# Rounding two chunks ahead, and another order of VectorE's step, in the analysis stage of a four-layer convolution kernel

### What does this kernel compute?

```python
x = x + _L0_conv_ref(_gn(x), L0_conv_weights_real, L0_conv_weights_imag)  # rfft2, 16 x 16 modes, irfft2
x = x + _L1_conv_ref(_gn(x), L1_conv_coeff_real, L1_conv_coeff_imag, L1_conv_proj)  # rfftn, 32 x 32 modes
x = x + _L2_conv_ref(_gn(x), L2_conv_W, L2_conv_b)    # 3x3
x = x + _L3_conv_ref(_gn(x), L3_conv_weight)          # 5x5, reflected edges
```

### Which lines change?

ScalarE rounds two chunks up front, and then in step k rounds chunk k+2 where it rounded k+1. VectorE subtracts chunk 0 up front. In step k it then takes the statistics of chunk k, subtracts chunk k+1, and takes the row sums of chunk k-1; the order was subtraction of k, statistics of k, row sums of k-1. The addition of the spectrum of the image before moves from step 2 to step 1. No buffer and no amount of work changes.

```diff
             def image(b, first, with_next):
                 for k in range(NCH):
-                    if k + 1 < NCH:
-                        high(b, k + 1)
+                    if k + 2 < NCH:
+                        high(b, k + 2)
                     elif with_next:
-                        high(b + 1, 0)
+                        high(b + 1, k + 2 - NCH)
...
             high(0, 0)
+            high(0, 1)
             image(0, True, True)
...
-            def image(b, first):
+            def low(b, k):
+                dve.wait_ge(high_ready, b * NCH + (k + 1))
+                dve.wait_ge(pool_high_ready, b * NCH + (k + 1))
+                nc.vector.tensor_tensor(*(channels(v, 0, CH - POOL_CH) for v in (
+                    parts[k][:, 1], tile[k], parts[k][:, 0])), ALU.subtract).then_inc(low_ready, 1)
+
+            def statistics(b, k):
+                for g, n in recorded(k):
+                    for h in range(2):
+                        last = nc.vector.bn_stats(
+                            records[:, b, n, 2 * h:2 * h + 2, :].rearrange("p n t -> p (n t)"),
+                            tile[k][:, h, GROUP * g:GROUP * (g + 1), :].rearrange("p c x -> p (c x)"))
+                last.then_inc(records_ready, 1)
+
+            def image(b, first, with_next):
                 for k in range(NCH):
-                    dve.wait_ge(high_ready, b * NCH + (k + 1))
-                    dve.wait_ge(pool_high_ready, b * NCH + (k + 1))
-                    nc.vector.tensor_tensor(*(channels(v, 0, CH - POOL_CH) for v in (
-                        parts[k][:, 1], tile[k], parts[k][:, 0])), ALU.subtract).then_inc(low_ready, 1)
-                    for g, n in recorded(k):
...
-                    last.then_inc(records_ready, 1)
+                    statistics(b, k)
+                    if k + 1 < NCH:
+                        low(b, k + 1)
+                    elif with_next:
+                        low(b + 1, 0)
                     if k:
                         take_rows(b, k - 1)
                     elif not first:
                         take_rows(b - 1, NCH - 1)
-                    if k == 2 and not first:
+                    if k == 1 and not first:
                         add_spectrum(b - 1)
 
-            image(0, True)
-            with dve.Fori(1, B) as b:
-                image(b, False)
+            low(0, 0)
+            image(0, True, True)
+            with dve.Fori(1, B - 1) as b:
+                image(b, False, True)
+            image(B - 1, False, False)
             take_rows(B - 1, NCH - 1)
             add_spectrum(B - 1)
```

### What did one profiled run look like?

How to read it: one execution, slowest core, us unless ns; L and a number is a source line. 1 busy time by engine, 2 the same in 40 slices (tenths; PEclk the granted TensorE clock), 3 DMA queues, 4 the chain that set the end, 5 groups by cost and what they waited for, 6 DMA issues and landing times.

```text
span 4780.6 us, 211698 instructions
## 1 busy us (share of the span) xinstructions
PE 4500.5 (94%) x89932; PEld 3976.3 (83%) x89932; DVE 2903.9 (61%) x5021; ACT 3035.9 (64%) x5094; POOL 511.2 (11%) x840
## 2 busy tenths in 40 slices
PE   7888583799999999999999999999999999999999
PEld 6888461679898889898889888888888888888877
DVE  7888696565656565656565656555555555565531
ACT  7888463456666666666666666666666666666655
POOL 5555240000000000000000000000000000000000
PEclk8887655799999999999999999999999999999999
DMA  9888214132323232323223232323232323231312
GB/s 294 269 270 275 74 44 120 41 81 60 86 65 85 66 78 73 78 74 77 75 71 81 69 82 69 83 65 87 60 91 60 91 56 96 51 100 47 91 29 55
DMA packets 509855, 444.48 MB, mean 93 GB/s; under 512 B 104304, under 2 KB 506480, under 8 KB 508912
## 3 DMA queue, kind: packets, MB, share of 16 engines
q1 hardware_dynamic: 508976, 431.87, 32.9%
HBM read 289.11 MB, written 142.61 MB: 90 GB/s over the span
## 4 chain that ended last, share of the span: by engine, by line
PE 81%; DVE 1%; SPq 0%; issue 0%; DMA 0%; ACT 0%; DVEq 0%; ACTq 0%
PE bank L1193 77%; PE bank L1174 3%; PE bank L1163 1%; DVE x L1597 1%; DVE n L1607 0%; SPq L142 0%; SPq L1078 0%; DMA x<-x_in 0%; SPq L133 0%; PE bank L1254 0%; PE bank L1261 0%; ACT x L1492 0%; DMA spec_parts<-spectrum_dram 0%; ACT x L1478 0%; ACT x L1460 0%
## 5 line engine op out<-in xcount | busy, mean ns | idle before, releaser
L1193 PE MATMUL bank<-x,w 64*64 64x512 f16 x40320 | 2553.2, 378 | 1.5 <-ACT x L1478 1.3
L1193 PEld LDWEIGHTS bank<-x,w 64*64 64x64 f16 x40320 | 1870.4, 105 | 250.6 <-issue 26.8
L1597 DVE TENSOR_TENSOR x<-bank,x 64x256 f32<-64x256 f32 x2048 | 865.5, 423 | 745.6 <-PE bank L1174 712.0
L1492 ACT ACTIVATE x<-bank,const 64x256 f32<-64x256 f32 x1792 | 887.4, 495 | 622.8 <-PE bank L1193 604.5
L1193 PE MATMUL bank<-n,w 64*64 64x387 f16 x24768 | 1212.9, 326 | 0.5 <-ACT x L1460 0.5
L1193 PEld LDWEIGHTS bank<-n,w 64*64 64x64 f16 x24768 | 1037.3, 105 | 84.7 <-issue 2.6
L1174 PE MATMUL bank<-waves_sb,wave 64*64 64x256 f16 x7680 | 1107.5, 268 | 0.0
L1174 PEld LDWEIGHTS bank<-waves_sb,wave 64*64 64x64 f16 x7680 | 808.5, 190 | 22.0 <-issue 0.4
L1621 DVE BATCH_NORM_STATS2 records_early<-x x576 | 312.4, 555 | 518.9 <-ACT x L1466 322.5
L1442 ACT ACTIVATE n<-x,rstd_b 128x512 f16<-128x512 f32 (+1 forms) x512 | 369.9, 723 | 335.6 <-DVE x L1597 335.6
L1693 DVE SCALAR_TENSOR_TENSOR x<-x,rstd 128x520 f16<-128x520 f32 (+1 forms) x464 | 345.9, 749 | 178.9 <-ACT x L1478 167.2
(11 more groups left out here) (166 smaller groups left out, 3183.3 us busy)
## 6 DMA issues: line engine op xcount, KB each, us to landing
x_chunk<-x_in SPq DMA_DIRECT2D x128, 1024.0 KB, 7.7
x<-x_in SPq DMA_DIRECT2D x1024, 128.0 KB, 2.6
y_out<-x SPq DMA_DIRECT2D x1024, 128.0 KB, 2.2
spec_parts<-spectrum_dram SPq DMA_DIRECT2D x256, 32.0 KB
coeff<-coeff_r_in SPq DMA_DIRECT2D x8, 512.0 KB, 3.6
coeff<-coeff_i_in SPq DMA_DIRECT2D x8, 512.0 KB, 4.6
spectrum_dram<-spec SPq DMA_DIRECT2D x16, 256.0 KB, 3.3
spectrum_dram<-diagonal SPq DMA_DIRECT2D x16, 256.0 KB, 3.5
```

Source lines behind the costliest of these rows:

```text
L1193: return nc.tensor.matmul(out[halves(j), 0:rows * width], w[halves(r), wh, a, b, halves(j ^ (s & 1))], src[halves(r), row + a:row + a + ro ...
L1492: last = nc.scalar.activation(place[HALF * h:HALF * (h + 1), 2 * (s % 2):2 * (s % 2) + 2, xi:W:2], src[out_of, h], ACT.Identity, bias=cons ...
L1597: last = nc.vector.tensor_tensor(x2[u % 2][HALF * xi:HALF * (xi + 1), h:ROWS:2, :], bank[4 + u % 2][half, :].rearrange("p (j w) -> p j w", ...
```

### How long did it take before?

| what | before |
|---|---|
| time, median of three (range) | 4782.51 us (4780.56 to 4785.73) |
| profiled execution: its own time, its span | 4782.43 us, 4780.6 us |
| 200 to 300 us: TensorE, VectorE, ScalarE, GpSimd busy | 87.71, 86.17, 84.17, 58.05 us |
| the same stretch: share of the DMA engines, GB/s, granted TensorE clock | 0.85, 270, 0.82 |
| two column passes seven images apart begin at | 272.82 and 488.68 us |
| 100 to 440 us: mean of VectorE's row sums (L391, two a chunk), of a record (L402) | 680 ns, 675 ns |

### What happened to the run time?

The edit hardly moved the run time (-0.23%).

The changed kernel takes 4771.7 us (4769.26 to 4775.16) against 4782.31 us (4779.47 to 4785.73): a ratio of 0.9977, 95% interval 0.9969 to 0.9985. It is 10.6 us faster; 26 had been forecast. The time lies inside the forecast range of 4742 to 4775 us, near its upper end.

The account below looks back on a forecast made before the run. TensorE's waits for the subtraction and the load chain through ScalarE were taken to bound an image: 30.84 to 28.8 us. Fifteen images at 2.0 us less save 30, the start returns about 4: 4756.5 us, range 4742 to 4775.

Parts of the forecast that it names:

- The wait that goes: TensorE's wait for VectorE's subtraction, 1.26 us at a step, about 3.4 us an image mostly this, should stop.
- The price in loads: ScalarE rounds chunk k+2 before squaring chunk k, delaying reloads of 8.40 us; chunk 2 lands about 1.1 us after ScalarE asks.
- Its sum of 28.8 us an image: Chain from one column pass's end through load, rounding, squares, copies, sums and column pass: 28.8 us, against 30.84 before.
- the column pass at 4.14 us: TensorE's column pass, last compute term of an image's chain, was taken to last 4.14 us, as in the profile before.
- The start: At the analysis stage's start, the first reload waits for chunk 2 to land, giving back about 4 us.
- The way to slower: Loads pace ScalarE every second step, plus part of a column pass: about 31.7 us an image, 4796 us; slower chance 0.07.

### Why was the prediction right in direction and too large?

An image has four row passes on TensorE, one for each chunk, and a column pass, which needs the row sums of all four chunks.

**Main cause of what was measured.** The new order of VectorE takes TensorE's wait away from the row passes, and that is the gain. But one wait of some 1.7 us an image comes up in front of the column pass, TensorE's granted clock falls from 1.00 to 0.50 in this wait or just behind it, and the column pass takes 5.41 us in the mean instead of the 4.14 of before. With eight matmuls put into that wait, whose result is not used and which keep the clock at 1.00, each pass takes 4.18 us and the kernel comes to 24.2 us under the one before instead of 10.6.

**The wait that goes: right.** The prediction said that TensorE would stop waiting for the subtraction. The four row passes, 5.8 us each with a wait of some 1.2 us between them before, mostly run as one of 22.78 us after. With VectorE's order changed and ScalarE's rounding left as it was, the kernel takes 4747.15 us, 36.9 under the one before.

**The price in loads: right in kind.** The prediction said that a load issued only after the rounding and the squares would land about 1.1 us after ScalarE asks for it. Between 100 and 440 us ScalarE stands 13 times for a load, 1.6 us in the mean (20.5/13). In the image around 250 to 282 us the load is issued at 254.18 and used at 262.61 us, 8.43 us later, after ScalarE has stood 1.92 us. The chain that the prediction followed (load, rounding, squares, row copies, row sums, column pass) is the one that sets an image there: from the end of a column pass to the next issue 7.7 us (7.5 in the prediction, though the terms that it names add up to 7.8), the load 8.4, rounding 2.7, squares 3.1, copies 1.1, sums 1.3, and the column pass. Its sum of 28.8 us an image is close to the 28.99 that the kernel takes with the clock held.

**The step that failed: the column pass at 4.14 us.** The prediction took its length from the profile of before, where the row pass ran straight into it and the granted clock was 1.00. Its own sum of 28.8 us an image, with 27.4 of work on TensorE, leaves TensorE idle in every image, and its chain puts the late row sums in front of the column pass; but it did not ask what an idle stretch there does to the clock. The term was worth 5.41 us, 1.27 more an image, of which 29.91 - 28.99 = 0.92 reached the image. The rest goes into other waits when the pass is short: in five such images ScalarE stands 0.29 to 0.52 us for a load right behind the row copies that follow the pass, where in four images with a slow pass it stands for none. Over fifteen images 0.92 is 13.8 us, and with the pass at 4.18 the kernel came to 24.2 us under the kernel before, against the 26 of the forecast.

**The start: right.** The first column pass was to come about 4 us later and comes 4.5 us later, at 59.76 us. The squares of chunk 0, which let its slot be loaded again, end at 28.6 us instead of 22.4, since ScalarE now rounds chunk 2 before them.

**The way to slower.** The prediction's rival was that loads pace ScalarE at every second step, which would be 31.7 us an image. The whole change did not come to that. With the early rounding and VectorE's old order an image takes 31.68 us in the mean and the kernel 4802.1, 18.1 us more than before; but that mean is made of eight images of 30.6 to 31.4 us and four of 33.2, so the agreement of the number does not show the rival's mechanism.

**What the two halves are worth.** The change joins a gain and a loss. VectorE's order alone gains 36.9 us; the early rounding, put in front of the squares, takes 26 of them back: the last column pass begins at 505.06 instead of 478.81 us, 8.4 of this already at the first. The prediction treated the early rounding as a part of the gain with a price; VectorE's order needs no chunk rounded earlier, since ScalarE already rounds chunk k+1 at the start of step k. The same early rounding put behind the squares, where it holds up no load, makes the fastest of all these kernels: 4731.63 us, 52.4 under the kernel before.

### What carries over to other kernels?

When a change moves a wait of TensorE, ask what stands behind the wait at its new place: the work there may run at the lower clock, even where the work behind the old place took no longer for it. A duration read where an engine came in running holds only as long as it comes in running. And where an engine both frees a buffer and waits for the next one, let it free first: here ScalarE's squares free a buffer and its rounding waits for the next load, and their order within one step was worth some 42 us (52.4 us under the kernel before with the squares first, 10.6 with the rounding first).

### What did the runs show of the hardware that was not expected?

- **A short wait can cost the clock, and its length alone does not decide.** Of thirteen column passes in each kernel, those behind waits of 1.57 to 2.03 us (the changed kernel) lost the clock ten times, those behind 1.27 to 1.39 us (VectorE's order alone changed) six times, those behind some 0.42 us (the changed kernel with the squares before the rounding) once. The wait of 1.57 us cost the clock, and one of 1.75 us did not; what decides is open. The Trainium skill, "TensorE: Matmul & The Clock Gate", section "What's actually happening", says that the throttled state is the default and that activity releases it. The changed kernel with eight matmuls in the wait agrees, with all of its passes at 4.15 to 4.21 us.
- **The row pass hardly minds the clock.** In the kernel before, a row pass ran at a granted clock of 0.72 and took 5.82 us:

```profile
267.17:272.99 5.82, 5.82 (x99) 0.72 1.08 347
```

  The row pass that begins at 276.79 us in the same trace ran at 1.00 and took 5.81 us. So the waits of before, behind which the clock also fell, cost little more than their own length, while a granted clock of 0.70 and 0.57 makes the column pass 35% and 56% longer (5.62 and 6.50 us against 4.17).
- **VectorE's subtraction is longer when GpSimd's runs under it.** With VectorE's order alone changed, 268 to 302 us:

```profile
275.37 2.15 POOL L321 TENSOR_TENSOR x_parts<-x_chunk,x_parts 128x1024 f16<-128x1024 f32 x1
...
275.79 4.94 DVE L397 TENSOR_TENSOR x_parts<-x_chunk,x_parts 128x3072 f16<-128x3072 f32 x1
...
280.66 1.27 DVE L391 TENSOR_TENSOR half_dft<-bank,half_dft 128x512 f16<-128x512 f32 x2
...
281.99 4.21 PE L300 MATMUL bank<-t_cols,half_dft 128*128 128x128 f16 x64 [1.35 <-DVE half_dft L391]
...
284.24 3.33 DVE L397 TENSOR_TENSOR x_parts<-x_chunk,x_parts 128x3072 f16<-128x3072 f32 x1
```

  4.94 us against 3.33 us for the same instruction without it, and the row sums (L391) that the column pass waits for stand right behind it. This fits the gap of 1.35 us in front of the column pass, but it was read from the trace and not tried by a run. The Trainium skill, "SBUF — State Buffer", section "Who interferes with whom", says that a `tensor_tensor` of VectorE with both inputs in SBUF contends with GpSimd's reads. These rows agree with it, 4.94 us under GpSimd's against 3.33 without.
